# A linear-attention stage and a local-attention stage on one core: the last feature batch written out with two local tiles in it, and the weighted sums moved to directly behind the scores

## The diff under test

1. In all engines the eighth batch of stage A leaves the loop and is written out step by step. Tile 0 of stage B (its input turn, query and key projections, sines, cosines and squares) is put between the last feature steps, in part on buffers of its own, and tile 1 behind them.
2. On DVE the residual sums and second layer norms of the last batches (`a_residual` of batches 6 and 7, `a_input2` of batches 5, 6 and 7) leave the block between the stages and go into steps 2 to 7 of stage B. `a_y` gets a second buffer, and the statistics a fourth, for it.
3. In `b_step` of PE, in every step of both layers, the weighted sums `b_weighted` go from behind `b_queries` to ahead of it, with a wait on `hT_sb`; on ACT `b_squares_q` goes from ahead of `b_exp` to behind it.

The diff, without the buffer declarations (`st6`, `st2`, `rstd` with four places, `a_y` with two):

```diff
@@ -337,11 +337,15 @@
         product_home = wide[2][:, 0:SEQ]
 
         def hT_home(l, i):
+            if l == 0 and i == 1:
+                return wide[1][:, 0:P]
             if l and i < 2:
                 return (bank[1], bank[0])[i][:, 0:P]
             return wide[0][:, 0:P]
 
         def qk_home(l, i, a):
+            if l == 0 and i == 0:
+                return wide[0][:, a * INNER:(a + 1) * INNER]
             if l and i == 0:
                 return wide[2][:, 512:1024] if a else bank[1][:]
             return wide[1][:, a * INNER:(a + 1) * INNER]
@@ -480,7 +484,7 @@
 
             def a_rstds(i, g):
                 pool.wait_ge(a_var[i], g + 1)
-                at = i * (1 + g % 2)
+                at = 2 * i + g % 2
                 inverse_root(rstd[:, at], st2[:, at, :, 1]).then_inc(a_rstd[i], 1)
 
             def a_head_norms(b):
@@ -516,7 +520,7 @@
                 x_rstds(b)
 
             a_head_norms(1)
-            for g in range(BATCH + 1):
+            for g in range(BATCH):
                 if g >= 2:
                     a_rstds(0, g - 2)
                 if FRONT <= g + 3 < BATCH:
@@ -545,10 +549,13 @@
 
                 if l == 0:
                     b_step(0)
+                    a_rstds(0, BATCH - 2)
+                    b_step(1)
                     a_rstds(0, BATCH - 1)
-                    a_rstds(1, BATCH - 1)
-                for k in range(0 if l else 1, TILES):
+                for k in range(0 if l else 2, TILES):
                     b_step(k)
+                    if l == 0 and k in (3, 5):
+                        a_rstds(1, BATCH - 2 + (k == 5))
 
 
                 def biased(m):
@@ -697,7 +704,7 @@
             x_turned_out(2)
             act.wait_ge(prep_done, 1)
             a_features_exp(0)
-            for g in range(BATCH):
+            for g in range(BATCH - 1):
                 a_step(g)
 
             for l in range(DEPTH):
@@ -762,12 +769,11 @@
                         b_weights_turned(k - 3, 1)
                     if 0 <= k - 4 < TILES:
                         b_out_turned(k - 4)
-                    if k < TILES:
-                        b_squares_q(k)
                     if 0 <= k - 2 < TILES:
                         b_exp(k - 2, 0)
                         b_exp(k - 2, 1)
                     if k < TILES:
+                        b_squares_q(k)
                         b_squares_k(k)
                     if 0 <= k - 1 < TILES:
                         b_values(k - 1)
@@ -808,13 +814,29 @@
                 if l == 0:
 
                     last = BATCH - 1
-                    a_values_out(last, 1)
+                    t = 4 * last
+                    a_features_exp(t + 1)
+                    a_values_out(last - 1, 1)
+                    a_scores_off(t)
+                    a_features_exp(t + 2)
+                    a_scores_off(t + 1)
+                    a_features_exp(t + 3)
+                    a_values_out(last, 0)
                     act.wait_ge(zeroed, B_SET)
                     b_shifted(0)
+                    a_scores_off(t + 2)
                     b_squares_q(0)
+                    a_scores_off(t + 3)
+                    a_turned_out(last - 1)
                     b_squares_k(0)
+                    a_values_out(last, 1)
+                    b_shifted(1)
+                    b_squares_q(1)
+                    b_squares_k(1)
                     a_turned_out(last)
-                    b_step(1)
+                    b_values(0)
+                    b_keys(0)
+                    b_queries(0)
                 else:
 
                     c_step(3, 3)
@@ -962,25 +984,27 @@
 
             def a_projected(g):
                 dve.wait_ge(ay_ps, g + 1)
-                V.tensor_tensor(a_y[:], bank[1][:, 0:SEQ].rearrange("p (u c) -> p u c", u=UPS),
+                y = a_y[:, g % 2]
+                V.tensor_tensor(y, bank[1][:, 0:SEQ].rearrange("p (u c) -> p u c", u=UPS),
                                 a_bout[:].unsqueeze(1).broadcast_to([P, UPS, CH]), ALU.add).then_inc(ay_sb, 1)
-                stats([a_y[:, u] for u in range(UPS)], st6[:, 0], st2[:, 0]).then_inc(a_var[0], 1)
+                stats([y[:, u] for u in range(UPS)], st6[:, g % 2], st2[:, g % 2]).then_inc(a_var[0], 1)
 
             def a_residual(g):
 
                 dve.wait_ge(a_rstd[0], g + 1)
+                y = a_y[:, g % 2]
                 for u in range(UPS):
-                    normalised(a_y[:, u], a_y[:, u], u, st2[:, 0], rstd[:, 0])
+                    normalised(y[:, u], y[:, u], u, st2[:, g % 2], rstd[:, g % 2])
                 dve.drain()
-                V.tensor_tensor(xt(x1, g, 0, UPS), xt(x1, g, 0, UPS), a_y[:], ALU.add)
-                at = 1 + g % 2
+                V.tensor_tensor(xt(x1, g, 0, UPS), xt(x1, g, 0, UPS), y, ALU.add)
+                at = 2 + g % 2
                 stats([one(x1, g, u) for u in range(UPS)], st6[:, at], st2[:, at]).then_inc(a_var[1], 1)
 
             def a_input2(g):
 
                 dve.wait_ge(a_rstd[1], g + 1)
                 for u in range(UPS):
-                    ins = normalised(one(xc, g, u), one(x1, g, u), u, st2[:, 1 + g % 2], rstd[:, 1 + g % 2])
+                    ins = normalised(one(xc, g, u), one(x1, g, u), u, st2[:, 2 + g % 2], rstd[:, 2 + g % 2])
                 ins.then_inc(xc_ready, 1)
 
             def a_step(g):
@@ -1227,23 +1251,34 @@
                 if l == 0:
 
                     last = BATCH - 1
+                    t = 4 * last
+                    a_projected(last - 2)
+                    a_features_clip(t + 1)
+                    a_scores_diag(t)
+                    a_features_clip(t + 2)
+                    masks_set()
+                    a_scores_diag(t + 1)
+                    a_residual(last - 2)
+                    a_features_clip(t + 3)
+                    a_scores_diag(t + 2)
+                    a_outputs(last - 1)
+                    dve.wait_ge(sqq_sb, 1)
+                    b_sine(0, 0)
+                    b_cosine(0, 0)
+                    a_input2(last - 3)
+                    a_scores_diag(t + 3)
+                    dve.wait_ge(sqk_sb, 1)
+                    b_sine(0, 1)
+                    b_cosine(0, 1)
+                    b_squared_norms(0)
                     a_projected(last - 1)
-                    a_residual(last - 1)
+                    b_rotated(0)
                     a_outputs(last)
-                    b_step(0)
-                    a_projected(last)
-                    masks_set()
-                    a_input2(last - 2)
-                    b_cosine(0, 0)
-                    b_cosine(0, 1)
-                    b_rotated(0)
-                    a_input2(last - 1)
                     b_normalised(0)
-                    a_residual(last)
                     b_squared_norms(1)
                     b_sine(1, 1)
                     b_sine(1, 0)
-                    a_input2(last)
+                    a_projected(last)
                 else:
 
                     for b in range(3, 6):
@@ -1260,6 +1295,11 @@
                     b_sine(1, 0)
                 for k in range(2, TILES + 3):
                     b_step(k)
+                    if l == 0 and 2 <= k <= 7:
+                        if k in (3, 5):
+                            a_residual(last - 1 + (k == 5))
+                        elif k != 6:
+                            a_input2({2: last - 2, 4: last - 1, 7: last}[k])
                     if k == TILES:
                         if l == 0:
                             dve.wait_ge(edge_zeroed, 1)
@@ -1464,6 +1504,10 @@
                     if i >= 4:
 
                         pe.wait_ge(o_ready, m - 3)
+                    elif l == 0 and i == 0:
+                        pe.wait_ge(feat_exp, 4 * BATCH)
+                    elif l == 0 and i == 2:
+                        pe.wait_ge(q_rot, 2)
                     T.transpose(hT_home(l, i), xc[:, i], ident[:]).then_inc(hT_ps, 1)
 
                 def b_project(i, a, out):
@@ -1474,13 +1518,13 @@
                 def b_queries(i):
                     m = l * STEPS_B + i
                     pe.wait_ge(hT_sb, 2 * m + 2)
-                    if i > l:
+                    if i > 1:
 
                         pe.wait_ge(q_rot, 2 * m)
                     b_project(i, 0, qk_home(l, i, 0)).then_inc(q_ps, 1)
 
                 def b_keys(i):
-                    if i > l:
+                    if i > 1:
 
                         pe.wait_ge(k_rot, 2 * (l * STEPS_B + i))
                     b_project(i, 1, qk_home(l, i, 1)).then_inc(k_ps, 1)
@@ -1552,6 +1596,7 @@
                     m, u = l * STEPS_B + i, i % UPS
                     if r == 0:
                         pe.wait_ge(vb_sb, 32 * m + 32)
+                        pe.wait_ge(hT_sb, 2 * (l * STEPS_B + min(i + 4, TILES)))
                     pe.wait_ge(pT_sb, 2 * m + r + 1)
                     for k in range(HP):
                         h = 2 * k + r
@@ -1586,11 +1631,11 @@
                         b_input_turned(k)
```

(44 more changed lines are left out.)

## The computation

```python
# x: (8, 256, 128)
# stage A, 16 heads of 8: random-feature linear attention, causal
q, k, v = split(layernorm(x) @ Wqkv + bqkv)
feat = lambda t: exp(clip(l2norm(t) @ omega * sqrt(2 s) - s, -20, 20)) * const     # 64 features a head
out[t] = sum_{u<=t} (feat(q_t).feat(k_u)) v_u / max(sum_{u<=t} feat(q_t).feat(k_u), 1e-6)
x = x + layernorm(out @ Wout + bout)
# stage B, on h = layernorm(x), two layers, 8 heads of 64, window of 64 keys and the 64 before
for l in range(2):
    q, k, v = split(shift_token(h) @ wqkv[l])
    q, k = rotary_xpos(l2norm(q) * q_scale[l], l2norm(k) * k_scale[l])
    h = h + (softmax(mask(8 q k^T)) @ v) @ wo[l]
    h = h + gated_gelu_mlp(layernorm(shift_token(h)))
x = x + layernorm(h)
```

## Where the time went without the edit

| | |
|---|---|
| time, median of three | 535.17 us |
| profiled execution, its time and its span | 535.11 us, 533.3 us |
| PE busy (share of the span) | 497.0 us (93%) |
| DVE busy | 445.3 us (83%) |
| ACT busy | 337.5 us (63%) |
| POOL busy | 253.4 us (48%) |

### Its profile

The page is one execution under the profiler, slowest core; times in us unless marked ns, Lnnn a source line. Parts: engine busy times, 40 slices in busy tenths (PEclk is TensorE's granted clock), DMA queues, the critical chain, the costliest instruction groups (busy, mean ns, idle before and its releaser), DMA issues.

```text
span 533.3 us, 13813 instructions
## 1 busy us (share of the span) xinstructions
PE 497.0 (93%) x5324; PEld 356.6 (67%) x5324; DVE 445.3 (83%) x935; ACT 337.5 (63%) x775; POOL 253.4 (48%) x232
## 2 busy tenths in 40 slices
PE   8789999999985889999999999988999999999993
PEld 3356666666662467777767789866777777778992
DVE  6767779878776999999999957599999999995775
ACT  3355555545543388888888763458888888877352
POOL 4587797678333442424334224243342434333376
PEclk9799999999999799999999999999999999999998
DMA  5400000000000011212212102001121411211002
GB/s 172 132 1 2 2 1 2 2 2 1 2 1 1 21 42 22 46 27 45 44 26 47 39 17 82 1 20 42 23 45 25 92 29 42 44 28 31 5 11 70
DMA packets 21837, 17.19 MB, mean 32 GB/s; under 512 B 9698, under 2 KB 17292, under 8 KB 21772
## 3 DMA queue, kind: packets, MB, share of 16 engines
q1 hardware_dynamic: 21772, 16.31, 12.8%
HBM read 5.69 MB, written 1.05 MB: 13 GB/s over the span
## 4 chain that ended last, share of the span: by engine, by line
PE 51%; POOLq 18%; issue 14%; POOL 6%; DVE 6%; ACT 2%; DMA 0%; DVEq 0%; SPq 0%; ACTq 0%
POOLq L477 15%; PE wide L1471 10%; PE wide L1616 6%; PE bank L1581 5%; PE wide L1560 5%; PE wide L1497 5%; PE wide L1530 4%; PE bank L1471 4%; PE wide L1626 3%; PE bank L1571 2%; PE wide L1548 2%; PE bank L1548 2%; POOL rstd L472 2%; POOLq L471 2%; PE wide L1516 2%
## 5 line engine op out<-in xcount | busy, mean ns | idle before, releaser
L476 POOL TENSOR_TENSOR b_rn<-b_ss,power 128x16 f32<-128x16 f32 x32 | 94.1, 2941 | 152.6 <-DVE b_ss L1101 152.5
L476 POOL TENSOR_TENSOR a_rn<-a_ss,power 128x64 f32<-128x64 f32 x7 | 74.0, 10567 | 20.1 <-DVE a_ss L920 20.1
L1471 PE MATMUL wide<-b_wqkv,hT 128*128 128x512 f32 x126 | 68.6, 633 | 5.8 <-DVE b_ra L852 4.9
L745 ACT ACTIVATE b_p<-wide,b_mx 128x128 f32<-128x128 f32 x256 | 69.3, 389 | 5.7 <-DVE b_mx L1124 5.7
L642 ACT ACTIVATE a_exp<-wide,feat_bias 128x1024 f32<-128x1024 f32 x32 | 35.6, 1113 | 29.1 <-PE wide L1320 28.9
L1343 PE MATMUL wide<-a_f 64*128 64x128 f32 x768 | 52.2, 283 | 0.0
L1343 PEld LDWEIGHTS wide<-a_f 64*128 64x128 f32 x768 | 46.4, 191 | 6.7 <-issue 5.5
L1616 PE MATMUL wide<-c_hT,c_w 128*128 128x256 f32 x192 | 46.4, 379 | 0.0
L1560 PEld LDWEIGHTS wide<-b_vb,b_pT 128*64 128x64 f32 x512 | 32.4, 137 | 20.7 <-issue 16.2
L1101 DVE TENSOR_REDUCE b_ss<-b_sq 128x16 f32<-128x1024 f32 x32 | 39.0, 1218 | 8.6 <-ACT b_sq L721 8.6
L852 DVE TENSOR_TENSOR a_S<-wide,causal 128x1024 f32<-128x1024 f32 x32 | 39.1, 1222 | 8.1 <-PE wide L1343 7.6
(11 more groups left out here) (167 smaller groups left out, 1127.1 us busy)
## 6 DMA issues: line engine op xcount, KB each, us to landing
b_vb<-b_v SPq DMA_DIRECT2D x64, 130.0 KB, 2.4
b_wqkv<-L_ffn_wqkv SPq DMA_DIRECT2D x2, 768.0 KB, 5.1
result<-xn SPq DMA_DIRECT2D x8, 128.0 KB, 1.8
xs<-xs SPq DMA_DIRECT2D x32, 31.8 KB
c_w<-L_ffn_w SPq DMA_DIRECT2D x4, 170.5 KB
x<-L_attn_x SPq DMA_DIRECT2D x1, 512.0 KB, 5.2
b_wo<-L_ffn_wo SPq DMA_DIRECT2D x2, 256.0 KB, 6.3
x<-L_attn_x SPq DMA_DIRECT2D x2, 128.0 KB, 2.3
```

The source lines that it names most:

```text
L476: G.tensor_tensor(out, x, power[:, 0:1].broadcast_to(list(out.shape)), ALU.pow)
L745: last = nc.scalar.activation(b_p[:, h], wide[2][:, h * KEYS:(h + 1) * KEYS], ACT.Exp, bias=b_mx[:, h:h + 1], scale=-1.0)
L1471: return T.matmul(out, hT[:, i // UPS % 2, at:at + P], b_wqkv[:, a * INNER:(a + 1) * INNER], start=True, stop=True)
```

## Forecast, written ahead of the run

PE was taken to bound stage B, with DVE close behind and limiting the turn. Gaps filled (3 us) plus norms absorbed (2.5 us), less about 1 us for coupling, gave 4.5 us: 530.7 us, between 526.5 and 534.5.

## Timing with the edit

The kernel now needs 1.5% less time.

The changed kernel takes 526.4 us (median of four runs, 525.95 to 529.42) against 535.32 us before: a ratio of 0.9846, with a 95% interval of 0.9826 to 0.9867. That is 8.9 us less, where 4.5 us had been forecast; the median lies 0.1 us under the lower end of the range. Three of the four runs lie between 525.95 and 526.78 us; the fourth, 529.42, has no trace. The profiled execution took 526.78 us, with a span of 525.0 us.

A forecast was written before the change was run, and what follows sets the result against it.

The forecast's parts named there:

- DVE sets the end of the turn: Turn between stages: DVE nearly full from 170 to 190, PE waits for it; what counts is how much earlier DVE gets through.
- The sum for the turn: Turn and the steps behind it: 3 + 2.5 = 5.5 us, less about 1 us, gives 4.5 us gained.
- The 3 us: DVE from 150 to 170: tile 0's products, sines and norms fill about 3 of 5.9 us idle.
- The 2.5 us: Stage B steps 2 to 7: DVE's idle time, about 0.45 us a step, absorbs some 2.5 us of moved layer norms.
- The microsecond for coupling: Taken off the turn's 5.5 us: about 1 us lost to coupling while both engines, PE and DVE, are full.
- the moved norms are paid back in part: Steps 2 to 7 on DVE: moved layer norms take some 5.6 us; some 2.5 us is absorbed, the rest paid back.
- The swap counted as zero: PE's steady steps: weighted sums ahead of queries change no amount of work, blocks take 1.08 and 1.10 us; gain zero.
- The strongest rival: Swap or its wait costs PE 0.2 us in 32 steps, moved norms delay rotation: about 538 us; chance of slower 0.13.
- The clock: PE in the turn, granted clock 0.55: the slow clock goes too, but DVE was the limit there; no gain counted.

## Review

### Why the prediction had the direction and half the size

**The main cause of the gain.** Two changes of nearly equal worth make up the 8.9 us (535.3 to 526.4 us), and the forecast had only the first. The rewritten turn between the stages alone took 530.93 us, 4.4 us less than before. The swap in the steady steps alone (weighted sums ahead of the queries on PE, squares of q behind the exponentials on ACT) took 531.56 us, 3.8 us less. The steady step fell from 8.45 to 8.25 us wherever both halves of the swap were in, and stayed at 8.45 us where only the turn was new. So the direction was right by a mechanism that was named, and the size of the whole was missed by the swap.

**That DVE sets the end of the turn: right.** The first maximum over the scores, DVE's first work on tile 0's scores, came at 175.80 us instead of 184.39. Filling DVE's gaps and moving its layer norms did that, and PE got its work earlier in consequence.

**The sum for the turn, 4.5 us: near in size, in part by luck.** The prediction added 3 us of DVE's gaps that are filled and 2.5 us of moved layer norms that the next steps absorb, and took 1 us off for coupling. Measured alone, the turn is worth 4.4 us by the times and 3.8 us by the traces. The 3 us were right: in the changed kernel the first maximum came 8.59 us early, and without the 5.6 us of work moved out (the estimate of the prediction) 3.0 us are left. The 2.5 us were too high: with the turn alone the first maximum came 7.72 us early and from the eighth on 3.80 us was left, so 3.9 of the 5.6 us was paid back and 1.7 us absorbed. The microsecond for coupling has no row behind it. What the traces show is a loss of another kind: in the profiled execution with the turn alone PE's granted clock fell to 0.50 ahead of the first maximum, and DVE waited 0.87 us that it didn't wait in the changed kernel.

**That the moved norms are paid back in part: right, but a benefit was missed.** The prediction let 2.5 of 5.6 us be absorbed and the rest be paid back. With the norms back in one block ahead of step 2 the kernel took 530.26 us, 3.9 us more than with them spread; the rest of the new turn, tile 0 among the last feature steps, then brought only 1.3 us over the kernel with the swap alone (531.56 us). In the block DVE stood idle for 1.71 and 0.67 us for inverse roots of POOL; spread over the steps, none of the norms waited. Spreading this chain, which goes back and forth between two engines, removed its waits, besides using the gaps.

**The swap counted as zero: wrong, and this is the step that failed.** The prediction said that the order of the weighted sums and the queries changes no amount of work on PE, and counted zero for it in the steady steps. The amount of work is the same; the time of the sequence isn't. The matmuls of one step, run on PE alone without any wait, take 8.45 us a round with the queries first and 8.25 us with the sums first. With the sums' 64-column weights replaced by 128-column ones, both orders take the same 10.74 to 10.75 us. So the 0.20 us belongs to the change of the weights' shape. In the old order the narrow sums stood between two blocks of full weights, and their first load waited 0.76 us, until the queries had streamed through. In the new order they stand behind the scores, which have 64-column weights too, and their first load waits 0.17 us, as the queries' did there before. That the 64-column shape is the condition is shown; what the array does in that time isn't. The Trainium skill, page "TensorEngine Tiling (Array Packing)", section "Key Properties", says that changing the tiling mode drains TensorE; the runs agree, with 0.20 us for one change of mode less in a round.

The trace before had the sign of it: weight loads at rest for 0.76 us in front of the weighted sums in 26 of 32 steps, in most of them marked "issue" (no wait that the profile shows), on an engine whose matmuls were shown as busy for 40 of 40 us. A PE at 100% by its matmul row was taken to be at its limit. After the change it is at 40 of 40 us again, with the steps 0.20 us shorter.

**The size of the swap's gain.** It isn't 32 times 0.20 us = 6.4 us. In the first steps of a layer PE isn't the limit, and there the squares behind the exponentials lengthen the way from one maximum to the next to 8.03 us, from 7.55 and 7.64 (0.87 us lost in layer 1; 0.75 us in layer 2, from 7.66 and 7.65). By the trace 3.66 us is left with the swap alone. The changed kernel takes 18.43 us from the first to the third maximum and the kernel with the turn alone 17.57 us, a difference of the same size, though the latter may be making up a late start there. That both parts together bring 0.7 us more than their sum is therefore not shown to be a gain of theirs: by the traces the surplus, 0.87 us, is all there at the first maximum, where the one execution had PE's clock low.

**The strongest rival, that the swap costs PE 0.2 us in each step: it has its case.** With PE's new order and the squares of q left ahead of the exponentials, the kernel took 535.25 us, as before the change, with a steady step of 8.68 us, 0.23 us more than with the old order of both. The queries come later, the squares wait for them, the exponentials wait for the squares, and PE waits for the exponentials. The small edit on ACT, which the prediction didn't weigh at all, is worth 8.9 us when PE has the new order. Alone, on PE's old order, it was not run.

**The clock: counted as zero, its share left open.** The prediction gave PE's slow clock in the turn nothing, since DVE was the limit there. From 170 to 180 us the granted clock was 0.55 before and is 1.00 after; of the two levels, 1.2 and 2.4 GHz, PE is at the upper one all through the turn now. Before, it fell between 170 and 172 us, as PE began to wait for DVE for 4.38 us, and rose between 180 and 182, and four matmuls for queries and keys took 3.75 us where the same four take 1.96 at the upper level. Yet DVE was idle for only 0.94 us between 170 and 190, so PE's slow matmuls can't have cost it more. A wait alone doesn't settle the clock: behind the same wait of 1.76 us it fell in the profiled execution with the turn alone and not in that of the changed kernel. No run separates it, but the executions give a size: over 20 of the kernel before, the mean granted clock ran from 0.976 to 0.987 and the time from 536.39 to 534.46 us, some 1.2 us for each 0.01. The four of the changed kernel had 0.986 to 0.989, 0.007 more in the mean. That makes some 0.9 us of the 8.9 go with the clock, an estimate.

### What to carry to other kernels

When PE is the limit, look at the weight-load row and at the shapes in it: group blocks whose stationary operands have the same shape, since here one narrow load behind full weights and 512-column matmuls stood exposed for 0.76 us a step, with all data ready. When you reorder one engine of a pipelined loop, go through what every other engine has in its program ahead of the consumer: here, on top of the new turn (530.93 us), the edit on PE brings 4.5 us with ACT's order adapted (526.4) and costs 4.3 us without (535.25). And a chain between two engines at a stage boundary got cheaper, by 3.9 us here, once its links stood in different steps of the loop that follows.

### What was unexpected of the hardware

The round with 128-column weights in the sums took 10.74 us against 8.25 us, 2.49 us more for the same 16 matmuls with the same 65 streamed columns (each has twice the weights, so every product is computed twice). In the rows, 32 loads with 128 columns take 3.65 us, one every 0.11 us; 32 loads with 64 columns, into the left and right half of the array by turns, take 1.01 us, in pairs that start 0.01 us apart, a new pair about every 0.06 us. The two halves working side by side explain a factor of two of that; why a pair also follows the last one faster than a full load does isn't shown. And PE's time was additive: its steady step inside the full kernel, with four other engines at work and waits for them in nearly every block, was that of PE alone to 0.01 us.
